# Queries, keys and values of four tiles prepared at once, and 1/(1-|q|²) spread over the partitions by DMA

## The chip, the core and the metric

One core of a Trainium2 chip runs the kernel, in one launch. The metric is the device time in microseconds, as the median of three executions; a profile was taken of one more execution. The core's engines run beside each other, each through its own queue of instructions: TensorE (PE), VectorE (DVE), ScalarE (ACT), GpSimd (POOL) and SyncE (SP), which only issues DMAs. Semaphores order the work between them. All DMAs of the core share 16 DMA engines.

## The reference

Four blocks, each with a residual and a layer norm, on x of 8 batches x 512 rows x 128: hyperbolic attention, a gated feed-forward, attention over the batch axis with contextual positions, and a second feed-forward. The change lies in the first two. Cut to what matters:

```python
def _hyperbolic_project(x, curvature):
    sqrt_c = jnp.sqrt(jnp.maximum(jnp.abs(curvature), EPS))
    norm = jnp.linalg.norm(x, axis=-1, keepdims=True)
    scaled_norm = sqrt_c * norm
    return x * (jnp.tanh(scaled_norm) / (scaled_norm + EPS))
...
q = _shape(query @ Wq.T + bq, B, L)      # k, v alike: 16 heads of 8
q = _hyperbolic_project(q, curvature)    # k, v alike
q = q * jax.nn.sigmoid(radial_weights)[None]
dist2 = q_norm2 + k_norm2_t - 2.0 * qk
denom = jnp.maximum((1.0 - q_norm2) * (1.0 - k_norm2_t), EPS)
cosh_arg = jnp.maximum(1.0 + 2.0 * dist2 / denom, 1.0 + EPS)
dist = jnp.arccosh(cosh_arg) / (sqrt_c + EPS)
attn = _softmax(-dist / math.sqrt(HEAD_DIM))
out = jnp.einsum('bhls,bhsd->bhld', attn, v) @ Wo.T + bo + (query @ Wb.T + bb)
x = _layernorm(x + out)
...
h = jax.nn.silu(gate) * up               # 384 wide; gate, up: x @ w.T
x = _layernorm(x + h @ w_down.T)
```

## The kernel before

The 4096 rows are 32 tiles of 128 rows (`TILES`), four to a batch (`QT`). A tile n of the attention is one batch (n // 4) and one group of four heads (n % 4, `GH`) with all 512 x 512 pairs of each head. Per head j of a tile:

- `head_r` (VectorE, L1301): r = min(1/(1-|q|²) * 1/(1-|k|²), 1/EPS), from a row of 1/(1-|q|²) that stands on all 128 partitions (`recip_q_bc`, RAS) and a column `recip_k`. It goes into U.
- `scores` (TensorE, L421): the squared distance as one product of rows `op_qk` that hold q and k split in three bf16 parts beside their squared norms.
- `head_u` (VectorE, L1318): U = max(scores, 0) * U.
- `head_root` (ScalarE, L752, L754, L757): the square roots. For two of the four heads both roots come from ScalarE, for the other two VectorE's `head_v` (L1327) makes the product under the root.
- `add` (GpSimd's queue, L1039): V += U as a DMA of 1 MB that accumulates.
- `head_log` (L772) and `head_exp` (L778) on ScalarE, then `weigh` (TensorE, L433) with the group of v that `gather_v` on GpSimd collects.

The functions of square root, logarithm and exponential lie in different tables of ScalarE, so three table loads stand in a tile. One loop body does a step of many tiles at once, each engine in an order written out by hand: in step i the roots and logarithms are those of tile i, the exponentials and the weighing those of i-1, `head_r`, `head_u` and `head_v` those of i+1, the layer norms, and the feed-forward with `silu`, `finish_silu` (VectorE) and `hidden` (GpSimd, L1053) those of i-5 to i-7.

The preparation of x tile k, 128 rows of it, runs ahead and goes through all engines, a step each: load (`load_x`, i+8), transposition and projection to q, k, v (TensorE, L397, L401), bias and copy into `y_qkv`, squares (`square_y`, GpSimd), sums and norms (`norm_newton`, i+7, L1237 to L1242), tanh (ScalarE), `project_to_ball` (i+6, L1254 to L1266), squares again (`square_yhat`), `split_rows` (GpSimd, L1010 to L1019), `ball_norms` (VectorE, L1280 to L1286), `split_scalars` (GpSimd, L1027 to L1034). SP turns the split rows by DMA transposes (`turn_pair`, L342). 1/(1-|q|²) travels as three more bf16 rows of the turned operand: `spread_pair` (TensorE, L410) multiplies them with a matrix that selects and sums them, which puts the row on all partitions, and ScalarE copies it out of PSUM (`keep_recip_q`, L766), four times a tile. `copy_up` (L1380) brings the up rows of the feed-forward from PSUM to SBUF for GpSimd. The setup ahead of the loop prepares eight tiles one after another.

## Time and profile before

| | |
|---|---|
| Median of three runs | 1767.28 us (1766.47 to 1768.06) |
| Profiled execution | 1767.96 us, span on the engines 1765.9 us |
| Busy: TensorE matmul / weight load | 1129.1 us (64%) / 484.5 us (27%) |
| VectorE / ScalarE / GpSimd | 1378.3 (78%) / 1230.5 (70%) / 623.4 us (35%) |
| Mean granted clock of TensorE | 0.734 |

Busy time is time with an instruction in the engine; for TensorE it includes waits for data in its pipeline. The clock is a share of full speed (2.4 GHz). In a timeline the bracket behind a row is the idle time ahead of it and what ended that; a row with a count stands for that many instructions one after another, its time for all of them. In the page's list of DMA issues the last number is the median from issue to landing.

### The profile page before, as it was taken

The page shows a single profiled execution, that of the slowest core. Times are in us where ns is not written, and L with a number is a line of the kernel's source. Part 1 is how long each engine was busy: PE and PEld are TensorE (multiplying, and loading weights), DVE is VectorE, ACT ScalarE, POOL GpSimd, SP SyncE. Part 2 cuts the span into 40 slices and gives each one's busy share as a digit, 9 for nine tenths or more (in the row PEclk, how much of TensorE's full clock was granted, in tenths as well). Part 3 has the DMA queues.
Part 4 walks back from the last instruction along what each step waited for, and adds up shares of the span by engine and source line. Part 5 has one row for each costly group of instructions (what it writes and reads, how often), then busy time and mean ns, then how long its engine had stood idle before and what let it go on. Part 6 is the DMA issues. An engine that isn't in the chain of part 4 may idle for free. (4 is left out here: it accounts for less than half of the span.)

```text
span 1765.9 us, 19239 instructions
## 1 busy us (share of the span) xinstructions
PE 1129.1 (64%) x3756; PEld 484.5 (27%) x3756; DVE 1378.3 (78%) x2688; ACT 1230.5 (70%) x1080; POOL 623.4 (35%) x957
## 2 busy tenths in 40 slices
PE   2244655776576666666666565555505988978897
PEld 0001111322232222222222222223303454453534
DVE  5797887999899989998999787763485877869721
ACT  3469999999998999899998999995202323333231
POOL 4424424344434343444343311110263543624400
PEclk9997666665666566656676666557756998999999
DMA  1067867866776677667766786664000000000000
GB/s 36 16 123 153 160 122 148 162 120 126 147 147 120 119 153 147 123 119 149 148 127 114 152 159 119 135 136 107 0 0 0 1 0 12 0 1 12 0 12 12
DMA packets 101779, 160.54 MB, mean 91 GB/s; under 512 B 73440, under 2 KB 83936, under 8 KB 85344
## 3 DMA queue, kind: packets, MB, share of 16 engines
q0 software_dynamic: 18432, 134.23, 38.2%
q1 hardware_dynamic: 83296, 25.73, 7.6%
q8 instruction: 20, 0.33, 0.1%
q14 instruction: 31, 0.25, 0.0%
HBM read 6.84 MB, written 2.10 MB: 5 GB/s over the span
## 5 line engine op out<-in xcount | busy, mean ns | idle before, releaser
L1318 DVE SCALAR_TENSOR_TENSOR u<-scores,u 128x1024 f32<-128x1024 f32 x256 | 301.4, 1219 | 25.2 <-PE scores L421 15.9
L421 PE MATMUL scores<-op_qk 64*128 64x512 bf16 x512 | 201.7, 518 | 100.2 <-DVE u L1318 98.9
L1301 DVE TENSOR_SCALAR u<-recip_q_bc,recip_k 128x512 f32<-128x512 f32 x512 | 242.7, 535 | 21.5 <-DMA v<-u 11.1
L772 ACT ACTIVATE w<-v 128x2048 f32<-128x2048 f32 x128 | 234.0, 1898 | 30.8 <-PE bc_pv L433 30.4
L778 ACT ACTIVATE w<-w,curvature_sb 128x2048 f32<-128x2048 f32 x128 | 245.8, 1991 | 0.4
L648 PE MATMUL scores<-u,qk_rows 128*128 128x512 f32 x512 | 221.7, 595 | 0.0
L433 PE MATMUL bc_pv<-w,v_group 128*9 128x512 f32 x1024 | 217.2, 685 | 6.4 <-ACT w L778 6.4
L1039 POOL DMA_DIRECT2D v<-u x128 | 112.0, 875 | 287.8 <-ACT u L754 223.3
L1053 POOL TENSOR_TENSOR silu_gate<-silu_gate,up 128x384 f32<-128x384 f32 x28 | 33.0, 1177 | 351.2 <-DVE silu_gate L1384 351.2
L1327 DVE SCALAR_TENSOR_TENSOR v<-u 128x2048 f32<-128x2048 f32 x64 | 147.9, 2312 | 0.3
L410 PE MATMUL bc_pv<-op_qk,sel_inv 64*128 64x512 bf16 x128 | 76.7, 599 | 93.1 <-ACT recip_q_bc L766 74.2
L648 PEld LDWEIGHTS scores<-u,qk_rows 128*128 128x128 f32 x512 | 98.2, 192 | 124.6 <-issue 123.7
L752 ACT ACTIVATE v<-u 128x2048 f32<-128x2048 f32 x64 | 122.3, 1911 | 8.4 <-DVE u L1318 8.0
L754 ACT ACTIVATE u<-u 128x2048 f32<-128x2048 f32 x64 | 122.3, 1910 | 2.0
L757 ACT ACTIVATE v<-v 128x2048 f32<-128x2048 f32 x64 | 122.5, 1915 | 1.0 <-DVE v L1327 1.0
L421 PEld LDWEIGHTS scores<-op_qk 64*128 64x128 bf16 x512 | 42.3, 109 | 220.1 <-DVE u L1318 115.0
L401 PE MATMUL wide<-w_qkvb_sb,x_t 128*128 128x512 f32 x64 | 62.6, 1078 | 59.8 <-DVE x_t L1213 59.8
L433 PEld LDWEIGHTS bc_pv<-w,v_group 128*9 128x9 f32 x1024 | 43.0, 99 | 172.4 <-issue 163.6
L323 POOL TENSOR_TENSOR recip_q_bc<-w 128x1024 f32<-128x1024 f32 x20 | 76.6, 3871 | 37.5 <-issue 18.9
L766 ACT COPY recip_q_bc<-bc_pv 128x512 f32<-128x512 f32 x124 | 71.2, 574 | 24.9 <-PE bc_pv L410 24.9
L317 POOL TENSOR_TENSOR recip_q_bc<-w 128x1024 f32<-128x1024 f32 x20 | 50.6, 2539 | 93.9 <-DVE w L1587 60.1
L904 ACT ACTIVATE u<-scores,qk_rows 128x512 f32<-128x512 f32 x32 | 22.0, 687 | 78.4 <-PE scores L648 78.4
(263 smaller groups left out, 2192.6 us busy)
## 6 DMA issues: line engine op xcount, KB each, us to landing
v<-u POOLq DMA_DIRECT2D x128, 1024.0 KB, 9.3
x_in<-in_x SPq DMA_DIRECT2D x32, 64.0 KB, 1.8
op_qk<-qk_rows SPq DMA_TRANSPOSE x128, 2.5
qk_rows<-in_h SPq DMA_DIRECT2D x2, 1024.0 KB
out_x<-x_res SPq DMA_DIRECT2D x8, 256.0 KB, 2.2
qk_rows<-in_w SPq DMA_DIRECT2D x3, 256.0 KB
w_qkvb_sb<-in_w_qkvb SPq DMA_DIRECT2D x1, 256.0 KB, 2.7
qk_rows<-in_pos_emb SPq DMA_DIRECT2D x16, 0.3 KB
```

Of the source, the lines that this page charges most:

```text
L421: ins = nc.tensor.matmul(SC[half][:, c, :], OP[64 * e:64 * e + 64, p, 1, kt * P:(kt + 1) * P], OP[64 * e:64 * e + 64, p, 0, :], start=True ...
L433: ins = nc.tensor.matmul(BCPV[32 * j:32 * j + HD + 1, :], VG[:, kt, j, :], W[:, j, kt * SEQ:(kt + 1) * SEQ], start=(kt == 0), stop=(kt == ...
L648: ins = nc.tensor.matmul(FB[m], w[:, k, m * P:(m + 1) * P], src[:, half, k, :], start=(k == 0), stop=(k == 3))
L752: nc.scalar.activation(V[:, j, :], U[:, j, :], ACT.Sqrt).then_inc(S["first_root"], 1)
L754: nc.scalar.activation(U[:, j, :], U[:, j, :], ACT.Sqrt, bias=1.0).then_inc(S["roots_done"], 1)
L757: nc.scalar.activation(V[:, j, :], V[:, j, :], ACT.Sqrt).then_inc(S["roots_done"], 1)
L772: nc.scalar.activation(W[:, j, :], V[:, j, :], ACT.Ln, bias=0.0 if j in TWO_ROOTS else 1.0, scale=1.0 if j in TWO_ROOTS else 2.0).then_inc ...
L778: nc.scalar.activation(W[:, j, :], W[:, j, :], ACT.Exp, scale=NEGS2 if j in TWO_ROOTS else NEGS).then_inc(S["e_done"], 1)
L1039: nc.gpsimd.dma_start(V[:, j, :], U[:, j, :], accum_op=ALU.add).then_inc(S[f"added_{j}"], 16)
L1301: ins = nc.vector.tensor_scalar(U[:, j, kt * SEQ:(kt + 1) * SEQ], RAS[:, j, :], RB[:, (b % 3) * QT + kt, ds(g * 4 + j, 1)], 1.0 / EPS, ALU ...
L1318: nc.vector.scalar_tensor_tensor(u, SC[half][:].rearrange("p a b -> p (a b)"), 0.0, u, ALU.max, ALU.mult).then_inc(S["u_done"], 1)
L1327: nc.vector.scalar_tensor_tensor(V[:, j, :], U[:, j, :], 1.0, U[:, j, :], ALU.add, ALU.mult).then_inc(S["v_done"], 1)
```

## The change

- The unit of preparation is a batch, four tiles. The x tiles are still projected one at a time, into `layer_turns` (YP), a buffer that the second layer owns otherwise. What follows is done once in four steps: with g = i % 4, `norm_newton`, the norm's root and tanh for batch i // 4 + 1 at g = 0, `project_to_ball` and GpSimd's `square_yhat`, `split_rows` and `split_lows` at g = 1, `ball_norms` and `split_scalars` at g = 2. The step g = 3 projects two x tiles, g = 0 none.
- 1/(1-|q|²) is written by VectorE into RQ, transposed by TensorE (`turn_rq`, g = 2, ahead of `weigh`), copied by ScalarE (`keep_rq`), stored to a DRAM buffer by SP (`store_rq`, 32 KB a batch), and loaded onto all partitions once a tile (`load_rq`, 1 MB landing in RAS), which waits until all four `head_r` of the tile before have read RAS. The four matmuls of L410, the four copies of L766, the selecting matrix and the three bf16 rows are gone.
- `finish_silu` multiplies by the up rows in PSUM; `copy_up` and GpSimd's `hidden` are gone.
- On GpSimd the four additions stand ahead of the preparation instead of between its pieces.
- The setup loads eight x tiles right behind the first weight, projects them in a row, and prepares batch 0 by four-tile instructions. Only batches 2 to 5 are a hardware loop, with four steps in its body.

Core of the diff:

```diff
+            def store_rq(b):
+
+                need(sp, "rq_ev", b + 1, alone=True)
+                sp.dma_start(rq_rows[b].rearrange("h (t q) -> (h t) q", t=QT), RQT[:]).then_inc(S["rq_stored"], 16)
+
+            def load_rq(n):
+
+                need(sp, "rq_stored", batch_count(n) * 4, alone=True)
+                need(sp, "r_done", 4 * n, alone=True)
+                rows = rq_rows[n // QT][ds((n % QT) * GH, GH), :].rearrange("a q -> (a q)")
+                sp.dma_start(RAS[:].rearrange("p a q -> p (a q)"), rows.partition_broadcast(P)).then_inc(S["rq_loaded"], 16)
...
-            def body(sp, i, has):
+                load_rq(1)
+
+            def body(sp, i, has, g, pre, proj):
                 if has(1):
                     turn_pair(i + 1, 1)
-                if has(8):
+                if proj and g in (0, 2, 3):
+                    load_x(i + (8, 0, 7, 7)[g])
+                if g == 2 and pre:
+                    store_rq((i - g) // QT + 1)
+                if has(2):
+                    turn_pair(i + 2, 0)
+                if g == 3 and proj:
                     load_x(i + 8)
                 if has(2):
-                    turn_pair(i + 2, 0)
+                    load_rq(i + 2)
 
             segments(sp, prologue, body, lambda sp: None, lambda sp: None)
```

```diff
+            def body(pe, i, has, g, pre, proj):
+                evacuated = projected(i, g, proj)
+                gated = i - 5 if has(-6) else 0
                 if has(-1):
-                    guard(i - 1, tiles_by(i + 8))
+                    guard(i - 1, evacuated, i - 6 if has(-7) else 0)
                 if has(1):
-                    spread_pair(i + 1, 0, 0, heads=(1,))
                     scores(i + 1, 0)
-                    spread_pair(i + 1, 1, 0)
                 if has(-6):
                     turn_y1(i - 6)
-                    ffn_up(i - 6)
+                    ffn_up(i - 6, evacuated)
                     ffn_gate(i - 6)
                 if has(1):
                     scores(i + 1, 1)
-                last_turn = 4 * i + 8 if has(1) else 4 * TILES
+                if g == 2 and pre:
+                    turn_rq((i - g) // QT + 1, i - 1 if has(-2) else 0)
                 if has(-1):
-                    weigh(i - 1, 0, last_turn)
-                    weigh(i - 1, 1, last_turn)
+                    weigh(i - 1, 0)
+                    weigh(i - 1, 1)
+                if g == 3 and proj:
+                    turn_x(i + 7, gated)
                 if has(1):
                     scores(i + 1, 2)
-                if has(1):
                     scores(i + 1, 3)
+                if g == 3 and proj:
+                    project_x(i + 7)
                 if has(-1):
-                    turn_o(i - 1)
+                    turn_o(i - 1, (i - g) // QT + (2 if g > 1 else 1) if pre else 0)
```

```diff
-            def keep_recip_q(n, j):
-                act.wait_ge(S["recip_q_ps"], 4 * n + j + 1)
-                need(act, "r_done", 4 * n - 4 + j + 1)
-                nc.scalar.copy(RAS[:, j, :], BCPV[:]).then_inc(S["recip_q_ev"], 1)
...
+            def keep_rq(b):
+                act.wait_ge(S["rq_ps"], b + 1)
+                need(act, "rq_stored", 16 * b)
+                nc.scalar.copy(RQT[:], PRQ).then_inc(S["rq_ev"], 1)
...
+                if g == 0 and pre:
+                    tanh((i - g) // QT + 1)
                 if has(-6):
                     silu(i - 6)
+                if g == 2 and pre:
+                    keep_rq((i - g) // QT + 1)
```

```diff
+            def body(pool, i, has, g, pre, proj):
+                b = (i - g) // QT + 1
                 if has(0):
                     add(i, 0)
-                if has(-1) and has(7):
-                    square_y(i + 7)
+                if g > 1 and proj:
+                    square_y(i + 6, g - 2)
+                if g == 0 and has(-1) and has(7):
+                    square_y(i + 7, 3)
                 if has(0):
                     add(i, 1)
-                if has(8):
-                    residual(i + 8)
+                if g > 0 and proj:
+                    residual(i + 7)
                 if has(0):
                     add(i, 2)
-                if has(6):
-                    square_yhat(i + 6)
+                    add(i, 3)
+                if g == 1 and pre:
+                    square_yhat(b)
+                    split_rows(b, i - 2 if has(-4) else None)
+                if g == 1 and pre:
+                    split_lows(b, True)
+                if g == 2 and pre:
+                    split_scalars(b)
                 if has(0):
-                    add(i, 3)
-                if has(-6):
-                    hidden(i - 6)
-                if has(6):
-                    split_rows(i + 6, i + 1)
-                if has(6):
-                    split_scalars(i + 6)
```

```diff
+            def ball_norms(b):
...
+                link(nc.vector.tensor_reduce(N2, YH2[:].rearrange("p (m d) -> p m d", d=HD), AX.X, ALU.add))
+                nc.vector.tensor_scalar(SS[:, 0, :], N2[:, 0:NH * QT], 0.25, None, ALU.mult)
+                link(nc.vector.tensor_copy(SS[:, 1, :], N2[:, NH * QT:2 * NH * QT]))
+                link(nc.vector.tensor_scalar(N2, SS[:].rearrange("p s h -> p (s h)"), -1.0, 1.0, ALU.mult, ALU.add))
+                nc.vector.tensor_scalar(N2, N2, TINY, FLOOR, ALU.add, ALU.max).then_inc(S["floored"], 1)
+                dve.wait_ge(S["floored"], b + 1)
+                need(dve, "rq_ps", b)
+                nc.vector.reciprocal(RQ[:].rearrange("p h e t -> p h t e"),
+                                     N2[:, 0:NH * QT].rearrange("p (h t e) -> p h t e", t=QT, e=2)).then_inc(S["scal_ready"], 1)
+                rb = RB[:, ds(b % 2, 1), :, :, :].rearrange("p s h t e -> p (s h t e)")
+                nc.vector.reciprocal(rb, N2[:, NH * QT:2 * NH * QT]).then_inc(S["rb_ready"], QT)
+
+            def head_r(n, g, j):
+
+                pair = 2 * g + j // 2
+                dve.wait_ge(S["rq_loaded"], 16 * n + 16)
...
-            def copy_up(k):
-                dve.wait_ge(S["up_ps"], k + 1)
-                need(dve, "h_ready", k)
-                nc.vector.tensor_copy(UPS[:], WIDE[:, 0:HID0]).then_inc(S["up_ev"], 1)
-
             def finish_silu(k):
                 dve.wait_ge(S["gate_tanh"], k + 1)
                 nc.vector.scalar_tensor_tensor(SG[:], SG[:], 1.0, GATE, ALU.add,
                                                ALU.mult).then_inc(S["silu_done"], 1)
+                dve.wait_ge(S["silu_done"], k + 1)
+                dve.wait_ge(S["up_ps"], k + 1)
+                nc.vector.tensor_tensor(SG[:], SG[:], WIDE[:, 0:HID0], ALU.mult).then_inc(S["h_ready"], 1)
```

VectorE at the start of a step that prepares (g = 1 after), from the wait for the tanh to the first `head_r`, before:

```order
L1254 RECIPROCAL recip_norm<-norms 128x48 [waits sn_ready]
L1256 TENSOR_TENSOR ratio<-tanh_norm,recip_norm 128x48 [waits th_ready,ball_chain]
L1258 TENSOR_TENSOR ratio<-ratio,radial_sb 128x16 [waits ball_chain]
L1261 TENSOR_TENSOR y_hat<-y_qkv,ratio 128x256 [waits split_chain,ball_chain]
L1266 TENSOR_TENSOR v_hat<-y_qkv,ratio 128x16x8 [waits vg_ready]
L1389 RECIPROCAL stats_b<-stats_b 128x1 [waits rstb]
L1391 TENSOR_SCALAR x_res<-yb,stats_b 128x128 [waits rstb_ready]
L1367 RECIPROCAL stats_a<-stats_a 128x1 [waits rsta]
L1369 TENSOR_SCALAR y<-ya,stats_a 128x128 [waits rsta_ready]
L1301 TENSOR_SCALAR u<-recip_q_bc,recip_k 128x512 [waits added_0,rb_ready,recip_q_ev]
```

After:

```order
L1271 TENSOR_SCALAR norms<-norms,curvature_sb 128x192 [waits sn_ready]
L1272 RECIPROCAL norms<-norms 128x192 [waits ball_chain]
L1274 TENSOR_TENSOR norms<-norms 128x192 [waits th_ready,ball_chain]
L1277 TENSOR_TENSOR norms<-norms,radial_sb 128x64 [waits ball_chain]
L1280 TENSOR_TENSOR y_hat<-layer_turns,norms 128x1024 [waits split_chain,ball_chain]
L1289 TENSOR_TENSOR v_hat<-layer_turns,norms 128x64x8 [waits vg_ready]
L1412 RECIPROCAL stats_b<-stats_b 128x1 [waits rstb]
L1414 TENSOR_SCALAR x_res<-yb,stats_b 128x128 [waits rstb_ready]
L1392 RECIPROCAL stats_a<-stats_a 128x1 [waits rsta]
L1394 TENSOR_SCALAR y<-ya,stats_a 128x128 [waits rsta_ready]
L1324 TENSOR_SCALAR u<-recip_q_bc,recip_k 128x512 [waits added_0,rb_ready,rq_loaded]
```

The same places of the queue hold instructions of four times the elements, in one step of four.

SP's queue in a step, before. `qk_rows` are the split rows, `op_qk` the turned operand:

```order
L342 DMA_TRANSPOSE op_qk<-qk_rows 128x4x128 [waits recip_q_ps,score_ps]
L342 DMA_TRANSPOSE op_qk<-qk_rows 128x4x128
L349 DMA x_in<-in_x 128x128 [waits xres_ready,xt_ps]
L342 DMA_TRANSPOSE op_qk<-qk_rows 128x4x128 [waits recip_q_ps,score_ps,qk_ready]
L342 DMA_TRANSPOSE op_qk<-qk_rows 128x4x128
```

After, in a step with g = 2; `recip_q_bc` is RAS:

```order
L372 DMA recip_q_bc<-recip_q_rows 128x2048 [waits r_done,rq_stored]
L353 DMA_TRANSPOSE op_qk<-qk_rows 128x4x128 [waits score_ps]
L353 DMA_TRANSPOSE op_qk<-qk_rows 128x4x128
L360 DMA x_in<-in_x 128x128 [waits xres_ready,xt_ps]
L365 DMA recip_q_rows<-recip_q_turned 64x128 [waits rq_ev]
L353 DMA_TRANSPOSE op_qk<-qk_rows 128x4x128 [waits score_ps,qk_ready]
L353 DMA_TRANSPOSE op_qk<-qk_rows 128x4x128
L372 DMA recip_q_bc<-recip_q_rows 128x2048 [waits r_done,rq_stored]
```

A transfer of 128 x 2048 stands at the end of each step, behind the transposes and ahead of those of the next, and the small store stands between.

GpSimd in a step, before. `v<-u` is the addition:

```order
L1039 DMA v<-u 128x2048 [waits roots_done]
L991 TENSOR_TENSOR y_sq<-y_qkv 128x384 [waits m_ready,qkvb_ev]
L1039 DMA v<-u 128x2048 [waits roots_done]
L986 TENSOR_TENSOR x_res<-x_in,b_ob_sb 128x128 [waits x_loaded]
L1039 DMA v<-u 128x2048 [waits roots_done]
L995 TENSOR_TENSOR y_hat_sq<-y_hat 128x256 [waits yhat_ready]
L1039 DMA v<-u 128x2048 [waits roots_done]
L1010 CAST qk_rows<-y_hat 128x16x2x8 [waits turned_1,turned_0,yhat_ready]
L1011 TENSOR_TENSOR split_r<-y_hat,qk_rows 128x256 [waits split_chain]
L1012 CAST qk_rows<-split_r 128x16x2x8 [waits split_chain]
L1014 TENSOR_TENSOR qk_rows<-split_r,qk_rows 128x8x2x8 [waits split_chain]
```

After, in a step with g = 1:

```order
L1075 DMA v<-u 128x2048 [waits roots_done] x2
L1017 TENSOR_TENSOR x_res<-x_in,b_ob_sb 128x128 [waits x_loaded]
L1075 DMA v<-u 128x2048 [waits roots_done] x2
L1028 TENSOR_TENSOR y_hat_sq<-y_hat 128x1024 [waits scal_ready,yhat_ready]
L1041 CAST qk_rows<-y_hat 128x128x8 [waits yhat_ready]
L1043 TENSOR_TENSOR y_hat<-y_hat,qk_rows 128x1024 [waits yhsq_ready,split_chain]
L1044 CAST qk_rows<-y_hat 128x128x8 [waits split_chain]
L1051 TENSOR_TENSOR qk_rows<-y_hat,qk_rows 128x64x8 [waits split_chain]
L1054 COPY qk_rows<-qk_rows 128x64x8 x2
```

All four additions now stand ahead of the squares and splits, which come as one block of a batch.

## Rows read from the trace of the kernel before

**Rows 1.** Windows, core 0: us, busy us (instructions) per engine, TensorE clock, DMA share, GB/s.
```profile
118.86:353.37 234.51, 137.80 (x443) 38.55 (x445) 202.45 (x380) 226.27 (x167) 82.73 (x164) 0.68 0.75 145
353.37:1059.49 706.12, 454.79 (x1613) 181.13 (x1611) 632.50 (x1312) 654.88 (x515) 275.66 (x514) 0.63 0.70 136
1059.49:1194.69 135.20, 79.32 (x304) 32.61 (x302) 94.73 (x168) 127.89 (x93) 19.72 (x24) 0.62 0.67 132
```

**Rows 2.** Timeline of ScalarE, tile in mid-stage: start, us, line, operation, idle before.
```profile
643.14 1.28 ACT L752 ACT_TABLE_LOAD   x1
644.44 1.91 ACT L752 ACTIVATE v<-u 128x2048 f32<-128x2048 f32 x1
...
654.90 0.58 ACT L766 COPY recip_q_bc<-bc_pv 128x512 f32<-128x512 f32 x1 [2.38 <-PE bc_pv L410]
...
661.68 7.68 ACT L778 ACTIVATE w<-w,curvature_sb 128x2048 f32<-128x2048 f32 x4
```

**Rows 3.** Timeline of VectorE around the same tile.
```profile
621.68 0.45 DVE L1254 RECIPROCAL recip_norm<-norms 128x48 f32<-128x48 f32 x1 [0.21 <-issue]
...
624.25 0.16 DVE L1389 RECIPROCAL stats_b<-stats_b 128x1 f32<-128x1 f32 x1 [0.79 <-ACT stats_b L783]
...
629.82 0.41 DVE L1280 TENSOR_REDUCE n<-y_hat_sq 128x32 f32<-128x256 f32 x1
...
631.34 0.49 DVE L1380 COPY up<-wide 128x384 f32<-128x384 f32 x1
631.76 0.17 DVE L1237 TENSOR_SCALAR norms<-norms 128x48 f32<-128x48 f32 x1
...
633.58 1.68 DVE L1301 TENSOR_SCALAR u<-recip_q_bc,recip_k 128x512 f32<-128x512 f32 x4 [0.18 <-issue]
...
638.11 2.55 DVE L1301 TENSOR_SCALAR u<-recip_q_bc,recip_k 128x512 f32<-128x512 f32 x4
...
643.66 1.80 DVE L1301 TENSOR_SCALAR u<-recip_q_bc,recip_k 128x512 f32<-128x512 f32 x4
```

**Rows 4.** Timelines of ScalarE, VectorE and TensorE where nothing more is prepared.
```profile
1092.51 7.31 ACT L772 ACTIVATE w<-v 128x2048 f32<-128x2048 f32 x4 [0.34 <-PE bc_pv L433]
1099.93 1.28 ACT L752 ACT_TABLE_LOAD   x1
...
1127.71 7.31 ACT L772 ACTIVATE w<-v 128x2048 f32<-128x2048 f32 x4 [2.51 <-PE bc_pv L433]
...
1082.45 1.68 DVE L1301 TENSOR_SCALAR u<-recip_q_bc,recip_k 128x512 f32<-128x512 f32 x4 [0.34 <-issue]
...
1114.00 0.16 DVE L1389 RECIPROCAL stats_b<-stats_b 128x1 f32<-128x1 f32 x1 [4.61 <-ACT stats_b L783]
...
1115.48 1.67 DVE L1301 TENSOR_SCALAR u<-recip_q_bc,recip_k 128x512 f32<-128x512 f32 x4 [0.34 <-issue]
...
1122.23 7.13 PE L433 MATMUL bc_pv<-w,v_group 128*9 128x512 f32 x32
```

**Rows 5.** DMA queue and issues: the page; transposes at 631:642; addition at 643:649.5.
```profile
q0 software_dynamic: 18432, 134.23, 38.2%
...
x_in<-in_x SPq DMA_DIRECT2D x32, 64.0 KB, 1.8
...
op_qk<-qk_rows SPq DMA_TRANSPOSE x2, 6.9
...
v<-u POOLq DMA_DIRECT2D x1, 1024.0 KB, 7.0
```

**Rows 6.** Timeline of GpSimd, same tile.
```profile
638.64 1.21 POOL L1053 TENSOR_TENSOR silu_gate<-silu_gate,up 128x384 f32<-128x384 f32 x1 [13.07 <-DVE silu_gate L1384]
```

**Rows 7.** Timeline of VectorE at the end of the setup.
```profile
69.47 0.29 DVE L1213 COPY x_t<-wide 128x128 f32<-128x128 f32 x1 [0.21 <-issue]
...
84.72 1.68 DVE L1301 TENSOR_SCALAR u<-recip_q_bc,recip_k 128x512 f32<-128x512 f32 x4
```

**Rows 8.** Chain that ended last, in the last feed-forward tiles of the first layer.
```profile
1236.31 1.00 POOL silu_gate L1053
```

519 lines of the change are left out of this document (248 added, 271 removed).

## The prediction

> **What bounds the kernel now.** I read the stages first [rows 1]. Of the 1765.9 us span, 118.86 are gone before the first logarithm, the hyperbolic attention takes 7 tiles at 33.5, 20 tiles at 35.3 and 4 tiles at 33.8 us, and 571 us after 1194.69 belong to parts that the change does not touch, but for a product in the feed-forward tiles there. ScalarE is busy 93% of the long stage and 96% of the first, VectorE 90% and 86%, GpSimd 39%. So the question is what stands on ScalarE and VectorE in a tile, and who waits there.
>
> ScalarE's timeline of one tile [rows 2] shows a table load at 643.14, two pairs of square roots, a wait of 2.38 us for the broadcast matmul of L410, the two last roots, and the exponentials at 661.68. The wait stands ahead of a copy that has no part in the roots behind it. VectorE's timeline around the same tile [rows 3] has one wait of note, 0.79 us for the variance root that ScalarE makes after its roots. Beside it the preparation of a later tile stands: project_to_ball from 621.47 (its first row less 0.21 of idle) to 623.46 (the next row less its wait), 2.0 us; ball_norms 629.82 to 631.34, 1.5; copy_up to 631.76, 0.45; norm_newton to 633.58, 1.8. Both engines are full, and they lean on each other once per tile.
>
> The last tiles, in which nothing is prepared any more, show the loop by itself [rows 4]. The root table at 1099.93 is followed by head_r (L1301) at 1115.48, 15.55 us later, and VectorE waited 4.61 us in it for ScalarE's variance root: the loop goes through ScalarE's roots there. From head_r to the logarithms it is 1092.51 - 1082.45 = 10.06 us in one tile and 1127.71 - 1115.48 = 12.23 in the next, where a wait of 2.51 for the weighing matmuls stands; the two alternate, at a granted clock of 0.62 over the stage. From the logarithms to the next roots it is 7.42. The loop is 33.0 or 35.2 us, 34.1 on average (33.8 by the stage).
>
> **The change, part by part.** The sum is made against the profiled execution, 1767.96 us, which stands 0.7 above the median of the three runs.
>
> *ScalarE.* Four copies (L766) and their wait for L410 leave each tile. Without copies the roots are a table load with its 1.30 to the first root [rows 2], then six roots of 1.91 and some hundredths between them, 12.9 us. VectorE answers the variance root 0.23 later and is at head_r 1.48 after that [rows 4]: 14.6 us instead of 15.55. The loop becomes 32.05 or 34.2, mean 33.1. This asks that addition 0 has landed by then: it is issued when the first head's two roots are done, 1.30 + 2 x 1.94 + some 0.5 = 5.7 us after the root table (estimate), and lands in 7.0 [rows 5], at 12.7. It fits, with 1.9 us in hand. ScalarE alone needs 7.42 + 12.9 + 0.3 (variance roots) + 1.28 + 7.68 + 0.6 (tanh) + 1.28 = 31.5 us, which is the floor of a tile.
>
> *VectorE.* Preparing four tiles by one instruction keeps each one's fixed part. Between once and four times today's cost the batch's 2.0, 1.5 and 1.8 become 2.0 to 8.0, 1.5 to 6.1 and 1.8 to 7.3. The nearest rows of size are L1254 with 48 elements at 0.45, L1380 with 384 at 0.49 and L1301 with 512 at 0.42 a piece [rows 3], so an instruction of 192 elements is under twice one of 48. I take 4.3, 3.3 and 2.9, or 1.1, 0.8 and 0.7 a tile for 5.2. copy_up goes (0.45), and the product in PSUM comes (0.55, L1380, the copy of the same 384 elements out of PSUM, takes 0.49). VectorE is shorter by 2.4 us a tile on average, but unevenly.
>
> *What is left of the preparation on the path.* In the second tile of a batch project_to_ball, 4.3 us, stands in one piece ahead of head_r. The 4.61 us of wait that the bare loop has there [rows 4] are partly filled by an x tile (about 1.7) and shrink by 0.9 with the shorter roots; 2.0 to 2.3 us of it are hidden and as much is not. I take 2.0. GpSimd now makes its splits in one block of a whole batch after the additions: beside them four L1301 take 2.55 us instead of 1.68 [rows 3], 0.9 in that tile. The Trainium skill ("SBUF — State Buffer", Who interferes with whom) says that VectorE and GpSimd hold a shared port pair exclusively, which the 2.55 against 1.68 agree with; no term changes by it. In the third tile the transpose of RQ stands on TensorE's queue ahead of the weighing matmuls and waits for ball_norms on VectorE, which ends about 7.6 us after head_r where weighing began 6.75 after it (1122.23 against 1115.48 [rows 4]): 0.8. Together 3.7 us per batch, 0.9 per tile: a full tile takes 33.1 + 0.9 = 34.0. Bounds: 31.5 if all of it hides, 35.3 if VectorE's order gives nothing.
>
> *The broadcast.* load_rq brings 1 MB per tile on SP's queue. The trace has no such transfer. From below it is an x load, 1.8 us; from above an addition of 1 MB, 7.0 alone [rows 5]. I take 6, near the row of its size. It is asked for when head_r(3) is done, which today is at 643.66 + 1.80 = 645.46 [rows 3], 2.3 us after the root table; it lands about 8.3 after that table, and head_r(0) wants it at 14.6. The additions start to move 7 us after the table, so it lies almost wholly in the time in which no addition does, and I cost it at nothing. Behind it on SP's queue stand the next turn_pair and load_x: an x load lands at about 9 and can meet the first addition. If that cover is gone, the price is one addition's share of the 16 engines, 1765.9 x 0.382 / 128 = 5.3 us [rows 5], for whoever stands behind.
>
> *GpSimd.* The product silu x up (L1053) leaves. 13.07 us of idle stood ahead of it [rows 6] and nobody but the down projection waited: nothing in the full tiles. In the two last feed-forward tiles after the attention it is in the chain with 1.00 us [rows 8] and a hand-over to GpSimd and back, some 0.5 each as an estimate; VectorE's 0.55 in its place gives about 1.5 a tile, -3.
>
> *Setup.* Today eight tiles go through one after another, the eighth x tile is with VectorE at 69.47, and the first head_r is at 84.72 [rows 7]. Afterwards weights and eight x tiles are there by 12.5 (eight more issues on SP ahead of the other weights), four projections end by 24.5, the four-tile squares, norms, roots and the ball by 35.6, splits by 41.8, scalars by 45.2, the 32 KB store by 47.7, and broadcast and transposes by 54.5. That is an estimate of one chain of four-tile instructions; its bounds are 36, had the whole chain the length of one tile's (a gain of 49), and 69, had it the length of today's eight (a gain of 15). I take 30. The first tile's roots also lose their copies and waits for L410: today 34.1 us lie between its head_r and the first logarithm (118.86 - 84.72); two pairs of roots, two head_v, the additions and tables need about 29. The first logarithm comes 35 earlier than 118.86.
>
> Sum: setup -35; first seven tiles 33.5 to 32.3 (the loop without its slow alternate and with little in it), -8; twenty tiles 35.3 to 34.0, -26; four tiles 33.8 to 33.1, -3; end -3. That is -75: **1693** on the profiled execution, **1692** on the median.
>
> **The rivals.** *A, the forecast*, own range 1670 to 1712.
>
> *B, ScalarE's own period.* If TensorE's weighing no longer makes every second tile longer (the granted clock was 0.68 in the first stage against 0.62) and the batch work hides, tiles run at 31.5 to 32.3: a further 31 x 1.2 = -37, hence 1655. For it: ScalarE's 93%. Against: 12.23 alternates at the clock of the bare loop, and TensorE loses only the four matmuls of L410, while its weighing (7.13 us [rows 4]) stays.
>
> *C, transfers collide.* The x load caught behind additions delays POOL's residual add, which stands between additions 1 and 2, by half an addition or more (2.6 to 3.5 us); the transposes asked for behind additions land late today already, after 6.9 us where an x load takes 1.8 [rows 5]. On half of the twenty tiles that is +28, giving 1720. For it: two transfers now meet the additions where one did. Against: broadcast and x load are asked for in the free gap. The Trainium skill ("DMA: Bandwidth & Descriptors", Queues, rings and completion order) says that each DMA engine takes turns between queues packet by packet; by it an x load would not starve behind additions and C would lose its first mechanism, giving 1692 as in A. The trace speaks rather for starving: the 6.9 us are those of transposes asked for while additions moved.
>
> *D, slower.* The broadcast has to wait until head_r(3) is done. The first addition is asked for 5.7 us after the root table, head_r(3) ends at 2.3: 3.4 us in hand. Where VectorE is later than that, the broadcast queues behind four additions, four times 5.3 = 21 us of the engines, and lands about 27 us after the table instead of 8; head_r(0) waits 12 or more, and the lateness renews itself in the next tile. In every second full tile that is +120, hence 1812; in all, 1930. For it: the batch pieces of 4.3 and 3.3 stand ahead of head_r(3) and fall on tiles where GpSimd is busy too. Against: ScalarE's exponentials and logarithms lie between them and the next roots, 17 us in which VectorE catches up.
>
> *E, it does not do what it says*: the shorter work is no bound and only the setup counts: 1767 - 38 = 1729. ScalarE's wait of 2.38 before the roots speaks against it.
>
> **How the numbers follow.** A 0.47, B 0.15, C 0.18, E 0.10, D 0.07, and 0.03 for a price not thought of. Point 1692. The range takes in B from its end 1655 and C and E to 1735; D lies outside. A measurement can tell about 0.2%, 3.5 us, from no change. Faster holds A, B, C, E: 0.90; same 0.02; slower 0.08.
>
> **What would show it.** Right: the first L752 near 91 us instead of 126; no L766; head_r 14.6 us after the root table, with the wait ahead of L1414 on ScalarE; load_rq landing within 6 to 7 us of issue; the tile with project_to_ball 2 to 3 us longer than its neighbours. Wrong: an idle time of VectorE ahead of L1324 put down to the transfer into recip_q_bc (D), additions 2 and 3 later against the root table with GpSimd waiting for x_in (C), a gain in setup under 20 us, or tiles at 31.5 (B).

## The result, and the profile after

| | before | after |
|---|---|---|
| Median of four, same chip | 1767.03 us (1766.47 to 1768.06) | 1750.62 us (1746.91 to 1752.94) |
| Profiled execution, span | 1767.96, 1765.9 | 1752.94, 1751.1 |
| VectorE / ScalarE / GpSimd busy | 1378.3 / 1230.5 / 623.4 | 1338.1 / 1148.4 / 495.0 |
| Mean granted clock of TensorE | 0.734 | 0.705 |

The ratio is 0.9904 [0.9891, 0.9917]: about 16 us faster, where 75 were forecast. 1750.6 lies outside the range of 1655 to 1735. The windows between the same first logarithms as in [rows 1], of the kernel after:

```profile
85.97:330.16 244.19, 124.75 (x418) 34.21 (x418) 200.16 (x285) 211.61 (x128) 69.97 (x83) 0.60 0.83 169
330.16:1045.50 715.34, 414.49 (x1541) 172.61 (x1539) 623.16 (x1082) 616.23 (x416) 192.97 (x225) 0.64 0.78 163
1045.50:1180.66 135.16, 74.84 (x286) 31.08 (x286) 92.61 (x168) 122.10 (x81) 15.26 (x20) 0.62 0.77 158
```

| stretch | before | after | difference | forecast |
|---|---|---|---|---|
| to the first logarithm | 118.86 | 85.97 | -32.9 | -35 |
| seven tiles | 234.5 | 244.2 | +9.7 | -8 |
| twenty tiles | 706.1 | 715.3 | +9.2 | -26 |
| four tiles | 135.2 | 135.2 | 0 | -3 |
| after them | 571.2 | 570.4 | -0.8 | -3 |

So the stretch up to the first logarithm pays for the whole gain. In the full tiles ScalarE has 38.7 us less to do than before and VectorE 9.3 less, and yet they take longer: something new is waited for. Which tiles it is, is seen when the period of a tile, from root table to root table, is summed by its place g in the batch, over tiles 4 to 27:

| sum of six tiles | g=0 | g=1 | g=2 | g=3 |
|---|---|---|---|---|
| before | 213.2 | 211.2 | 205.4 | 210.7 |
| after | 222.3 | 235.3 | 198.9 | 198.5 |

The tiles of g = 2 and 3 run at 33.1, those of g = 1 at 39.2, with `project_to_ball` and GpSimd's block (its squares and splits of a whole batch, L1028 to L1056) in them. VectorE in one of them (start, us, line, operation, idle before), then GpSimd beside it:

```profile
813.35 0.32 DVE L1271 TENSOR_SCALAR norms<-norms,curvature_sb 128x192 f32<-128x192 f32 x1
...
817.48 0.15 DVE L1412 RECIPROCAL stats_b<-stats_b 128x1 f32<-128x1 f32 x1
817.79 2.87 DVE L1414 TENSOR_SCALAR x_res<-yb,stats_b 128x128 f32 x1 [0.15 <-DVE stats_b L1412]
820.58 0.15 DVE L1392 RECIPROCAL stats_a<-stats_a 128x1 f32<-128x1 f32 x1
820.76 2.30 DVE L1394 TENSOR_SCALAR y<-ya,stats_a 128x128 f32<-128x128 f32 x1
822.99 3.34 DVE L1324 TENSOR_SCALAR u<-recip_q_bc,recip_k 128x512 f32<-128x512 f32 x4
```

```profile
817.37 2.22 POOL L1028 TENSOR_TENSOR y_hat_sq<-y_hat 128x1024 f32<-128x1024 f32 x1
819.27 1.30 POOL L1041 CAST qk_rows<-y_hat 128x1024 f32 x1
820.85 2.13 POOL L1043 TENSOR_TENSOR y_hat<-y_hat,qk_rows 128x1024 f32<-128x1024 f32 x1 [0.29 <-POOL qk_rows L1041]
```

The ball takes 817.48 - 813.35 = 4.1 us, as forecast. But then two layer-norm steps of 128 elements a row take 2.87 and 2.30 us. The first ends at 820.66, behind two GpSimd instructions, the second of which ends at 820.57; the other ends at 823.06, where GpSimd's instruction beside it ends at 822.98. In the tile of g = 0 the first of them takes 0.35, and there VectorE's timeline has something else:

```profile
779.51 0.16 DVE L1412 RECIPROCAL stats_b<-stats_b 128x1 f32<-128x1 f32 x1 [2.67 <-issue]
779.85 0.35 DVE L1414 TENSOR_SCALAR x_res<-yb,stats_b 128x128 f32 x1 [0.17 <-DVE stats_b L1412]
...
785.45 0.48 DVE L1324 TENSOR_SCALAR u<-recip_q_bc,recip_k 128x512 f32<-128x512 f32 x1 [3.31 <-issue]
...
788.35 0.25 DVE L1255 TENSOR_SCALAR norms<-norms 128x192 f32<-128x192 f32 x1
```

Six microseconds of idle time that no semaphore explains, at the place where the hardware loop's body begins again. All three returns to the start of the body have it: 2.90 and 3.08 us, 2.74 and 3.88, 2.67 and 3.31. The newton behind it is late by it, and ScalarE, whose tanh stands ahead of its logarithms, waits 4.93 us for that:

```profile
791.16 0.36 ACT L821 ACTIVATE norms<-norms 128x192 f32<-128x192 f32 x1 [4.93 <-DVE norms L1259]
791.92 1.28 ACT L806 ACT_TABLE_LOAD   x1
796.42 7.31 ACT L806 ACTIVATE w<-v 128x2048 f32<-128x2048 f32 x4 [3.22 <-PE bc_pv L460]
```

The third thing stands in the last tiles, where nothing is prepared. There ScalarE's wait for the weighing stands ahead of the table load:

```profile
1079.10 1.28 ACT L806 ACT_TABLE_LOAD   x1 [4.18 <-PE bc_pv L460]
```

Before, the same wait of 2.51 stood behind the table load [rows 4], as it does at 796.42 above: the load of 1.28 us was over before the weighing ended. Now it follows the weighing. The kernel before had tiles 2 to 4, 8 to 23 and 26 to 29 in hardware loops; after the change only 8 to 23 are, and the other sixteen are written out.

### The profile page after: what moved, and what is told of

Read it like the earlier page. It is cut to its first block and busy times, and to the rows that moved or that the text cites. A ratio compares the mean times of both kernels' runs of the same rounds, so it can differ in the third digit from the quotient of the medians.

```text
span 1751.1 us, 15155 instructions
## 1 busy us (share of the span) xinstructions
PE 1060.2 (61%) x3638; PEld 469.7 (27%) x3638; DVE 1338.1 (76%) x2227; ACT 1148.4 (66%) x876; POOL 495.0 (28%) x467
## 5 line engine op out<-in xcount | busy, mean ns | idle before, releaser
L448 PE MATMUL scores<-op_qk 64*128 64x512 bf16 x512 | 197.3, 507 | 158.4 <-DVE u L1343 147.7
L1324 DVE TENSOR_SCALAR u<-recip_q_bc,recip_k 128x512 f32<-128x512 f32 x512 | 253.5, 556 | 40.4 <-DMA v<-u 22.7
L1075 POOL DMA_DIRECT2D v<-u x128 | 115.6, 948 | 403.2 <-ACT u L787 347.4
L490 PE MATMUL small<-ident_f,y 128*128 128x128 f32 x28 | 13.3, 475 | 161.4 <-DVE y L1394 161.4
L1082 POOL COPY v_group<-v_hat 128x144 f32<-128x144 f32 (+1 forms) x32 | 11.5, 360 | 302.3 <-PE bc_pv L460 302.3
L497 PE MATMUL wide<-y_t,w_up_sb 128*128 128x128 f32 x168 | 46.2, 448 | 59.8 <-DVE y_t L1400 59.8
## 6 DMA issues: line engine op xcount, KB each, us to landing
v<-u POOLq DMA_DIRECT2D x128, 1024.0 KB, 10.3
```

The costliest lines, as they stand in the source:

```text
L448: ins = nc.tensor.matmul(SC[half][:, c, :], OP[64 * e:64 * e + 64, p, 1, kt * P:(kt + 1) * P], OP[64 * e:64 * e + 64, p, 0, :], start=True ...
L1324: ins = nc.vector.tensor_scalar(U[:, j, kt * SEQ:(kt + 1) * SEQ], RAS[:, j, :], rb, 1.0 / EPS, ALU.mult, ALU.min)
```

## The experiments

The theories at the start: L, GpSimd's block of a batch slows VectorE; F, the loop's back edge, where VectorE idles; O, `project_to_ball` and the tanh are in a bad place of the order; X, the broadcast takes time from other transfers; C, TensorE's lower clock makes the weighing long; H, the product in PSUM costs VectorE more than it saves. Every ratio is to the kernel before, measured on the same chip; [ ] is its 95% interval. Differences in us are between medians and can be off by some 3 us.

**A small block.** GpSimd's squares and splits work on a sixteenth of their elements, the last part (`split_lows`) on an eighth, for batches 2 to 7; batch 1 stays whole. The kernel leaves out that work, so it does not compute the reference. One line of the edit:

```diff
-                nc.gpsimd.tensor_tensor(YH2[:], YH[:], YH[:], ALU.mult)
+                nc.gpsimd.tensor_tensor(YH2[:, 0:64 * part], YH[:, 0:64 * part], YH[:, 0:64 * part], ALU.mult)
```

> GpSimd's block of squares and splits (L1028 to L1056) works on a sixteenth (its last part an eighth) of the elements for batches 2 to 7; batches 0 and 1 stay whole, so six of the seven steps with g = 1 are relieved. What it computes is not the reference. Theory L (VectorE's instructions stand still behind GpSimd's long instructions in the step with project_to_ball: in the changed kernel's trace its instructions there take 7.6 to 8.9 us more than at their fastest, against 1.4 to 2.1 in other steps): the steps with g = 1 of batches 2 to 7 become 6 to 7 us shorter, 36 to 42 us in all, about 1712. Theory O (the place of the pieces and who waits behind them decides, not the lock): no more than 1 us a batch, 1745. Theory F (code fetch at the loop's back edge): no change in those steps.

Measured 1725.4 us, 0.9771 [0.9746, 0.9796]: -25. The g = 1 tiles sum to 199.8 instead of 235.3, some 10 us of which the other tiles give back. VectorE, same place:

```profile
520.24 0.40 DVE L1414 TENSOR_SCALAR x_res<-yb,stats_b 128x128 f32 x1 [0.15 <-DVE stats_b L1412]
...
520.74 0.49 DVE L1394 TENSOR_SCALAR y<-ya,stats_a 128x128 f32<-128x128 f32 x1
...
521.15 1.71 DVE L1324 TENSOR_SCALAR u<-recip_q_bc,recip_k 128x512 f32<-128x512 f32 x4
```

The ball stays in its place; the slowing of the layer norm is gone. L holds, with less gain than the 36 to 42 expected, since the other tiles give some of it back.

**No hardware loop.** Batches 2 to 5 are written out.

```diff
-((0, 0), (1, 1), (2, BATCH - 3), (BATCH - 2, BATCH - 2), (BATCH - 1, BATCH - 1))
+((0, 0), (1, 1), (2, 2), (3, 3), (4, 4), (5, 5), (6, 6), (7, 7))
```

> Batches 2 to 5 written out instead of a hardware loop; nothing else. 
1751.57 us, 0.9908 [0.9891, 0.9925], the same as the change. But the sum hides two movements: g = 0 falls from 222.3 to 199.9, and g = 1, 2, 3 rise to 242.7, 208.6 and 205.5. The idle rows of 2.67 and 3.31 are gone, so F is there. What took it back was seen on ScalarE, where in every tile the logarithm now follows its table load by 0.01 or 0.02 us, as in the last four:

```profile
505.44 1.28 ACT L806 ACT_TABLE_LOAD   x1 [2.90 <-PE bc_pv L460]
506.74 7.31 ACT L806 ACTIVATE w<-v 128x2048 f32<-128x2048 f32 x4
```

This gave theory T. `head_log` waits for the addition first and for the weighing second. In code written out, the table load ahead of the logarithm is held by the wait for the weighing, the second one. In the loop it is not: there the weighing holds only the logarithm.

**Ball and tanh later.** `project_to_ball` behind the first `head_u`, the tanh one step on.

> project_to_ball moved from the front of the step g = 1 to behind the first head_u, and the batch's tanh on ScalarE from behind the exponentials of g = 0 to ahead of those of g = 1. Theory O (position): ScalarE no longer waits 4.9 us for norm_newton ahead of the logarithm's table, head_r(0) of g = 1 no longer stands behind 4.1 us of project_to_ball, and GpSimd's block starts about 7 us later, beside other instructions of VectorE: 4 to 8 us a batch less, seven batches, 1700 to 1720. Theory L alone: GpSimd's block meets just as many instructions of VectorE, only others: 10 us less at most, 1740 to 1750.

1755.42 us (1748.08 to 1771.86), 0.9918 [0.989, 0.9947]: no gain, and a spread of 24 us. O falls: even the fastest of the four, 1748.08, is far from the 1700 to 1720 of that theory. In the profiled execution, the slowest, the g = 1 tiles sum to 199.2, but those of g = 2 to 248.1: the cost moved with the block. It shows also why the time spreads: rival D's collision, in tile 26, which takes 48.16 us. VectorE there, then the DMA issues of 990 to 1030 (the last number is the median from issue to landing):

```profile
1019.97 1.67 DVE L1324 TENSOR_SCALAR u<-recip_q_bc,recip_k 128x512 f32<-128x512 f32 x4 [11.97 <-DMA v<-u]
```

```profile
v<-u POOLq DMA_DIRECT2D x4, 1024.0 KB, 25.0
recip_q_bc<-recip_q_rows SPq DMA_DIRECT2D x1, 1024.0 KB, 7.5
op_qk<-qk_rows SPq DMA_TRANSPOSE x3, 20.7
```

The broadcast is asked for at 996.36 and the first addition at 996.68, with transposes right behind. The addition lands 23 us later. The broadcast moves first, and from 1003 to 1014 the mean is 44 GB/s, where the stage's mean after the change is 163. The mechanism was priced as full additions ahead of a broadcast; here it is the addition that is late.

**No broadcast.** 30 of the 32 loads into RAS are left out; `head_r` then works on the rows of tile 1.

> load_rq for tiles 2 to 31 is left out; RAS keeps the rows of tile 1. What it computes is not the reference. My prediction costed these 30 transfers of 1 MB at nothing. If that holds, 1747 to 1751. Theory B (the 16 DMA engines' time matters: the additions or code fetch wait for it): in the trace only 6.3 us of VectorE's idle time are put down to this transfer; up to 3 us a tile if it delays additions and fetches, 1660 to 1740.

1746.66 us, 0.9886 [0.987, 0.9903]: 30 transfers of 1 MB cost 4 us in all. X falls.

**The hidden product back on GpSimd**, with `copy_up`.

> One part of the change undone: copy_up on VectorE and the product with the up rows on GpSimd, behind the additions and ahead of the squares and splits. My prediction had this part at nothing in the full tiles and 3 us at the end: 1754. If the product on VectorE costs (0.55 us a tile ahead of head_r): up to 10 us less. If GpSimd's product lies beside VectorE's instructions and delays them: 1755 to 1765.

1739.32 us, 0.9834 [0.9816, 0.9852], so 11 faster and not slower. g = 1 fell from 235.3 to 208.4, and g = 2 rose from 198.9 to 216.9. The product stands ahead of the block on GpSimd and waits for VectorE, so it held the block back past the layer norms (their instruction takes 0.35 in every g = 1 tile of the loop): a side effect on L. Whether it pays without that was asked again below.

**More matmuls for the clock**: 8 in a tile, then 24, into a PSUM bank that is free then, behind each root.

```diff
+                if has(0) and has(1):
+                    need(pe, "ot_ev", i if has(-1) else 0)
+                    for q in range(GH):
+                        pe.wait_ge(S["roots_done"], 4 * i + q + 1)
+                        for _ in range(6):
+                            nc.tensor.matmul(BCPV[:, 0:2 * P], ..., start=True, stop=True)
```

> The changed kernel with matmuls without a consumer where the four of L410 stood: behind each of the tile's roots (in TensorE's idle stretch ahead of head_r) two bf16 matmuls of 256 columns into bc_pv, as many columns as L410 had. Theory C (the change took TensorE's work out of that stretch, and the granted clock of the weighing that follows fell: in the last tiles weighing takes 7.1 to 7.4 us in four tiles of five, where before it took 5.3 and 7.1 in turn): weighing is fast in every second tile again, the last tiles fall from 34.4 to 33 on average and the others by as much, 30 x 1.2 = 36 us less, about 1715. Without theory C: the same 1750 or a little more.

> As the run before, with six such matmuls behind each root instead of two, about 7 us of TensorE a tile. Theory C: at least as much time in the fast clock as with two each, weighing near 5.3 us in most tiles; the last of the matmuls can delay the transposition of y by about 1 us a tile. 1695 to 1720. Without it: 1760 to 1780, since they stand ahead of that transposition.

1747.86 us, 0.9881 [0.9865, 0.9898], and 1750.07, 0.9908 [0.9885, 0.9931]. Neither comes near the 1695 to 1720 of theory C. The 24 raise the mean granted clock from 0.705 to 0.751, but not the pace of the weighing. A window around one weighing in the last tiles and the weighing itself, of the kernel after, then of the one with 24 (a window's numbers are us, busy us per engine, clock, DMA share, GB/s):

```profile
1073.00:1081.00 8.00, 8.00 (x35) 1.54 (x35) 4.37 (x8) 3.81 (x4) 0.14 (x1) 0.70 1.09 189
1073.00 7.71 PE L460 MATMUL bc_pv<-w,v_group 128*9 128x512 f32 x32
```

```profile
1070.10:1078.00 7.90, 7.90 (x36) 1.62 (x36) 4.92 (x8) 3.44 (x4) 0.30 (x1) 0.73 1.09 185
1070.12 7.43 PE L460 MATMUL bc_pv<-w,v_group 128*9 128x512 f32 x32
```

The clock there goes from 0.70 to 0.73 and the weighing from 7.71 to 7.43 us. Over all 32 tiles the weighing averages 6.74 us after the change and 6.77 with the 24 matmuls; in the kernel before it was 6.79. So the lower mean clock did not make the weighing longer on average, and C falls. What a higher clock within the weighing would be worth was not tested.

**The block in pieces.** All rows, but GpSimd's instructions in four pieces each (the lows in two).

```diff
-                nc.gpsimd.tensor_tensor(YH2[:], YH[:], YH[:], ALU.mult).then_inc(S["yhsq_ready"], 1)
+                for q in range(4):
+                    c = slice(256 * q, 256 * q + 256)
+                    ins = nc.gpsimd.tensor_tensor(YH2[:, c], YH[:, c], YH[:, c], ALU.mult)
+                ins.then_inc(S["yhsq_ready"], 1)
```

> GpSimd's block with the same elements in four times as many instructions (the last part twice). Theory L in its sharp form (an instruction of VectorE that needs what GpSimd holds stands still until GpSimd's present instruction ends, so its length counts): VectorE's small instructions of the layer norm, 2.87 and 2.30 us in the trace, fall to about 0.9, and the steps with g = 1 get 3 us shorter, 21 us in all, about 1730. If only the total of GpSimd's busy time counts: no shorter, and by the fixed part of 22 more instructions a batch up to 1760.

1724.6 us, 0.9756 [0.974, 0.9773]: -26, as much as leaving most of the work out. VectorE, same place:

```profile
518.70 0.35 DVE L1425 TENSOR_SCALAR x_res<-yb,stats_b 128x128 f32 x1 [0.15 <-DVE stats_b L1423]
...
519.15 0.45 DVE L1405 TENSOR_SCALAR y<-ya,stats_a 128x128 f32<-128x128 f32 x1
...
519.52 2.67 DVE L1335 TENSOR_SCALAR u<-recip_q_bc,recip_k 128x512 f32<-128x512 f32 x4
```

In this tile VectorE gets in between the pieces. The four `head_r` still take 2.67 us against 1.67 alone. But it is not so everywhere: in tile 25 the same layer-norm instruction took 3.96 us beside pieces of some 0.66, so it stood longer than any one of them.

**The two waits of the logarithm swapped**, to test T.

```diff
-                roots_added(act, n, j)
                 need(act, "pv_done", 2 * n - 1 + j // 2)
+                roots_added(act, n, j)
```

> The changed kernel with the two waits of head_log in the other order: pv_done first, added second. Where the code is written out, the first of two waits sits on the table load ahead of the logarithm and the second on the logarithm itself, so the wait for weighing then no longer holds the table load back. Theory T (before, tiles 2 to 4, 8 to 23 and 26 to 29 were loops and their table load ended up to 2.8 us ahead of the logarithm; in the changed kernel only 8 to 23 are, and in the others the logarithm follows the table load by 0.01 us): about 1.3 us less in each of the 7 to 12 written-out tiles whose logarithm waits for weighing, 9 to 15 us, 1736 to 1741. Without T: 1750.

1760.63 us, 0.9972 [0.9961, 0.9982]: 10 slower than the change, where 9 to 15 faster were expected for tiles written out, and nothing for the loop. By stretch it is both: tiles 1 to 7, written out, from 210.0 to 198.5; tiles 7 to 27 from 717.2 to 736.5. In the loop the swapped order does what the first order did outside:

```profile
502.07 1.28 ACT L806 ACT_TABLE_LOAD   x1 [4.79 <-PE bc_pv L460]
503.37 7.31 ACT L806 ACTIVATE w<-v 128x2048 f32<-128x2048 f32 x4
```

Sixteen looped tiles by 1.28 is 20.5, near the +19. So T is a matter of form: written out, the table load is held by the last of the two waits, in the loop by the first. The expectation above had the direction right for written-out code but named the wrong wait: it puts the first one on the table load. Why the two forms differ is not shown.

**Both forms right**: no loop and the swap (first), or the loop with the swap only where the count is a constant (second).

> The written-out kernel with the waits of head_log in the other order. Writing it out alone gave nothing in sum, although the steps g = 0 became 6 to 7 us shorter. Theory F and T together: the back edge's 6 us in three steps were real, and were given back because 16 more tiles got their table load behind the wait; with both removed 15 to 30 us less than the written-out kernel, 1720 to 1736. If the loop's cost was not real, it equals the run with the other order alone.

> The changed kernel with its loop, the two waits of head_log in the other order only where the code is written out. Theory T: as the run with the other order everywhere in tiles 1 to 7 (11.5 us less) but without its 19 us more in the looped tiles: 1735 to 1740. The rest to the written-out kernel with the other order, 1726, is then the back edge (theory F), 10 to 14 us. If T were not the cause: 1750 or more.

1726.01 us, 0.9765 [0.9738, 0.9792], and 1736.8, 0.9837 [0.9818, 0.9857]. T alone is -13.8; the last four tiles, from root table to root table, fall from 136.1 to 132.5, 33.1 each. The 10.8 between the two is F, the back edge. ScalarE without loop and with the swap, the table load done ahead of the wait again:

```profile
526.89 1.28 ACT L806 ACT_TABLE_LOAD   x1
533.97 7.31 ACT L806 ACTIVATE w<-v 128x2048 f32<-128x2048 f32 x4 [5.79 <-PE bc_pv L460]
```

**No loop, the swap and the pieces together, and the product again.**

> As the run before, and GpSimd's block in four times as many instructions, which alone gave 26 us. If the three causes (lock, back edge, table load) are separate, their gains add up: 26 + 15 to 30 less than 1750, 1695 to 1710. If they cover each other, 1710 to 1724.

> As the run before, with copy_up on VectorE and the product with the up rows back on GpSimd, ahead of the block. Alone that gave 11 us. If it did so by moving GpSimd's block away from VectorE's layer norm, the shorter instructions leave nothing of that: the same or up to 5 us more than the run before. If VectorE's product itself costs: 5 to 11 us less.

1699.61 us, 0.9613 [0.9597, 0.9629]: -51, the sum of -25 and -26. What the pieces did not cure is seen in tile 13, on VectorE and then GpSimd:

```profile
511.66 3.70 DVE L1425 TENSOR_SCALAR x_res<-yb,stats_b 128x128 f32<-128x128 f32 x1
```

```profile
511.57 2.63 POOL L1030 TENSOR_TENSOR y_hat_sq<-y_hat 128x256 f32<-128x256 f32 x4
513.85 1.75 POOL L1046 CAST qk_rows<-y_hat 128x256 bf16<-128x256 f32 x4
```

The layer-norm instruction starts 0.09 us behind the first piece and stands across all four squares and most of the casts. Tiles 9, 21 and 25 are alike (3.68 to 3.69); in tile 17, where it starts 0.5 us behind the first piece, it takes 0.52.

With the product on GpSimd the kernel takes 1721.38, 0.9744 [0.9728, 0.976]: 22 more, where at most 5 were expected, so the change was right to take it off. g = 2 has it all (193.3 to 224.9). The 22 are not the price of the product itself. It pushes the block back into the next tile, whose additions stand behind it: the first one is asked for 10.65 us after the root table of tile 14 instead of 5.44, and VectorE waits for it:

```profile
550.75 1.67 DVE L1345 TENSOR_SCALAR u<-recip_q_bc,recip_k 128x512 f32<-128x512 f32 x4 [3.97 <-DMA v<-u]
```

So H falls for the kernel as a whole; what the product costs on VectorE alone was not measured.

**Finer pieces, and the block held.** First eight pieces. Then four, but the block waits until the first `head_r` of the next tile is done:

```diff
                 if g == 1 and pre:
+                    need(pool, "r_done", 4 * i + 5, alone=True)
                     square_yhat(b)
```

> The written-out kernel with the other order and GpSimd's block in eight instructions where the best one so far (1699.6) has four. If only the length of one instruction counts, VectorE's stalls in the steps g = 1 halve again (5 us to 3): 10 to 14 us less, 1686 to 1690. If the lock has a price for each hand-over between the two engines, or GpSimd's total busy time counts: 1697 to 1705.

> The best one so far (1699.6), with GpSimd's block waiting until the next tile's first head_r is done, so that it no longer lies beside the layer norm and that head_r; it ends about 4 us later, where nothing waits for it (GpSimd is idle for 7 us behind it). If what lies beside the block counts: head_r(0) comes at 14 to 15 us after the root table in the steps g = 1 instead of 17.5, up to 3 us a batch less, 1680 to 1690. If the block delays VectorE as much wherever it stands: 1697 to 1703.

Eight pieces give nothing more: 1700.99 us, 0.9637 [0.9618, 0.9656]. The layer-norm instruction still takes 3.19 us in four of the five g = 1 tiles from 9 to 25, beside pieces of 0.4, so the length of one piece is not what counts. Holding the block gives 12.4: **1687.17 us** (1684.42 to 1688.95), 0.9545 [0.9529, 0.9561], the fastest version. The g = 1 tiles go from 213.7 to 200.4; VectorE's layer norms and, in most of these tiles, its first four `head_r` are now alone:

```profile
498.32 0.34 DVE L1426 TENSOR_SCALAR x_res<-yb,stats_b 128x128 f32<-128x128 f32 x1
...
498.78 0.35 DVE L1406 TENSOR_SCALAR y<-ya,stats_a 128x128 f32<-128x128 f32 x1
499.04 1.67 DVE L1336 TENSOR_SCALAR u<-recip_q_bc,recip_k 128x512 f32<-128x512 f32 x4
```

## Why the prediction was wrong

The forecast was 1692, the change took 1750.6, and the change with three causes removed took 1687.2. The 63.4 us between the last two split as measured, each within some 3 us (the rows add up to 63.0):

| cause | removed by | us |
|---|---|---|
| L, GpSimd's block beside VectorE | pieces, then held | 26 + 12.4 |
| T, a wait ahead of a table load | order of two waits | 13.8 |
| F, back edge of the loop | no loop | 10.8 |

That 1687 lies near 1692 is in part luck. Not all of T is new: nine of the sixteen tiles written out were so before, and the swap acts on them too. And two terms of the setup were off by some 2 and 5 us in opposite directions.

Point by point, by the prediction's steps:

- *Setup* -35, measured -32.9: the first logarithm was forecast at 83.9 and stands at 85.97. The sum is right, its parts less so. The first `head_r` comes 32.3 us earlier (52.39 instead of 84.72) where 30 were taken; from there to the first logarithm it is 33.6 instead of 34.1, where 29 were forecast. ScalarE waits 7.41 us there for `norm_newton`, ahead of the tanh that stands before the logarithms.
- *The roots without copies.* head_r 14.6 after the root table; 13.53 in the last tiles. Mechanism right, the term 1.1 too long.
- *VectorE's batch pieces* 4.3, 3.3 and 2.9; measured 4.1, 3.0 and 2.7. Right. The gain of 2.4 a tile stated for VectorE comes to 2.5 or 2.6 from its own terms; it enters no sum.
- *GpSimd's block*, "0.9 in that tile": **the step that failed most.** It was read from four `head_r` that took 2.55 instead of 1.68 [rows 3] beside a GpSimd instruction of 1.21 [rows 6]. Removing what the block does to VectorE was worth 38.4 us over seven batches, 5.5 a batch. With batch-sized instructions two tiny operations of the layer norm, right on the way to head_r, take 2.87 and 2.30. Of VectorE's instructions each over the fastest of the same kind, 6.6 to 8.5 us add up in the g = 1 tiles, 0.2 to 1.4 in others. The Trainium skill ("SBUF — State Buffer", Who interferes with whom) says that the port pair the two share is held exclusively; the prediction named that with the words that no term changes by it. The trace of the change agrees with the rule (820.66 beside 820.57, 823.06 beside 822.98), and a term should have changed by it. The length of one GpSimd instruction does not set the price alone, though: 3.70 us beside pieces of some 0.66.
- *The first seven tiles* at 32.3 "with little in it" had next to nothing for the batch work. Two of the seven are tiles with g = 1, 1 and 5, and take 38.9 and 38.1 us: the same step missed there, at four `head_r` of 7.82 us.
- *The loop at 33.1.* From root table to root table 33.1 once T is gone (132.5 for four tiles); between first logarithms, as the forecast counted, 129.4 where 132.4 was forecast. In the change it is 135.2: the prediction took the place of the wait for the weighing from rows of looped code [rows 4] and did not ask whether writing code out moves it. The change took seven tiles, 2 to 4 and 26 to 29, out of loops. A term that was missing.
- *The back edge.* The loop's body became four steps, and the forecast had no term for it: 6.0 to 6.6 us at each of the three returns, and the tanh behind them. Missing. In the kernel before, with a body of one step, no idle time of VectorE put down to "issue" reaches 0.8 us in the attention.
- *The broadcast at nothing*: 4 us for 30, landing 5.3 after issue against 6. Right in the full tiles. VectorE waits for it twice, 2.18 and 4.12 us, both ahead of the first logarithm.
- *The hidden product* at nothing, -3 at the end: the end gave -0.8. Whether it is worth anything in the full tiles depends on where GpSimd's block lies: putting it back was worth -11 beside the long block and +22 with the block in pieces.
- *Rivals.* B's period of 31.5 was reached in two tiles of g = 3 alone (31.52 us), and the weighing takes 7.0 us or more in 21 of 32 tiles. C would need x loads late by 2.6 to 3.5; their median landing is 2.9 where it was 1.8, and without the broadcast 4 us come back instead of 28. D's collision is real, but in the full tiles of the change the 3.4 us in hand held; it took a displaced order to bring it. E, "only the setup counts", is what the total looks like, for another reason: the shorter work was a bound, and three costs that the forecast lacked or had too small ate it.

For the 12.4 of holding the block the layer norm alone would be enough: its instruction took some 3.7 us in four tiles and takes 0.34 with the block held, 13.4 us in all. The four `head_r` behind it give some 6 us more over five tiles, so not all of the sum reaches the total.

What stays open is what VectorE waits for at the back edge. The trace shows no releaser, but within each of its six idle stretches one transfer of a DMA queue for instructions begins. Here is that queue, q14, from 776.84 to 779.51 and from 782.14 to 785.45 (packets, MB, share of the 16 engines):

```profile
q14 instruction: 1, 0.01, 1.0%
q14 instruction: 1, 0.01, 0.6%
```

That fits the theory that the code of a long body is fetched again. It does not show it, as the rows do not say for which engine a transfer is. Open too is when a VectorE instruction gets in between two pieces of GpSimd's and when it stands across several.

## What to carry to other kernels

Before batching small instructions of one engine into large ones, ask which short operation of the neighbour on the critical path will run beside them, and price it at least at the length of the large instruction, not at a share of it. Cutting the large instruction into pieces can give most of the stall back, but not reliably; keeping it away from the critical operations did. When a change turns looped code into written-out code or lengthens a loop's body, read again on which instruction each wait stands, above all around table loads, and look for idle time put down to "issue" where the body begins. Sum the periods by their place in the body before averaging: here two places lost and two gained, and the mean showed neither.

## What the runs showed of the hardware

- A VectorE instruction of 128 elements a row took 2.87 us beside GpSimd instructions of 2.22 and 1.30 us, against 0.35 alone. With the same GpSimd bytes in four instructions it took 0.35 to 0.52 in some tiles and 3.68 to 3.96 in others, with eight up to 3.19; with the GpSimd work moved behind it, 0.34.
- A wait that holds a table load costs its 1.28 us in each tile, though the load needs nothing that is waited for: 13.8 us in the change, and 19 when the wrong order was put into the loop. Written out, the load was held by the last of two waits, in the loop by the first.
- The start of a hardware loop's body of four steps cost VectorE 6.0 to 6.6 us of idle time at each return; without the loop, and its knock-on with it, 10.8 us less.
- With a broadcast, an addition and DMA transposes asked for within 4 us, the rate fell to 44 GB/s for 11 us, and the addition, which else lands in 10.3, took 23.
- 24 more matmuls in a tile raised the mean granted clock by 0.046 and changed neither the mean length of the weighing nor the time.
